# The unmasked middle key tile goes to the shared PSUM bank, and V's second weight block is requested in quarters

**Trace summary.** One profiled execution on the slowest core, in us unless ns is written; L12 is line 12 of the kernel. 1 busy time (PEld: TensorE's weight loads), 2 busy tenths in 40 slices (PEclk: granted clock), 3 DMA queues, 4 the chain that ended last, 5 costly groups with the idle time before them and its releaser, 6 DMA issues.

```text
span 1095.8 us, 19327 instructions; the slowest of 8 cores (1091.8 to 1095.8 us)
## 1 busy us (share of the span) xinstructions
PE 1023.7 (93%) x6284; PEld 537.9 (49%) x6284; DVE 744.8 (68%) x1286; ACT 442.7 (40%) x737; POOL 204.8 (19%) x222
## 2 busy tenths in 40 slices
PE   0899999999999999999998888888888899999998
PEld 0455444444444444444443466666666644444443
DVE  2783344488888763596788599999999666662212
ACT  1785333333333332211111699999999600000000
POOL 0012000000000000001000366666667500000000
PEclk9999999999999999999999899999999999999999
DMA  8987889854858857837300122554227273226322
GB/s 164 284 273 139 160 171 211 174 139 119 220 155 200 210 142 186 187 132 140 130 22 0 40 78 79 137 174 117 41 80 116 40 235 53 39 39 213 113 77 77
DMA packets 57381, 145.35 MB, mean 133 GB/s; under 512 B 21698, under 2 KB 25794, under 8 KB 53314
## 3 DMA queue, kind: packets, MB, share of 16 engines
q1 hardware_dynamic: 45858, 103.19, 30.8%
q0 software_dynamic: 11424, 40.90, 21.8%
HBM read 147.21 MB, written 26.21 MB: 158 GB/s over the span
## 4 chain that ended last, share of the span: by engine, by line
PE 60%; DVE 16%; issue 8%; DMA 8%; ACT 7%; DVEq 1%; POOL 0%; ACTq 0%; SPq 0%; POOLq 0%
PE ps L482 27%; PE ps L678 10%; PE ps L584 10%; PE ps L473 6%; DVE RW L946 5%; ACT RW L781 4%; DMA RC<-rrT 2%; DMA RW<-wqkv 2%; DVE RB L872 2%; DVE tmp L870 2%; DVE tmp L869 2%; PE ps L553 2%; ACT sq L781 2%; DMA RC<-sinT 2%; DMA ffhbm<-stg 1%
## 5 line engine op out<-in xcount | busy, mean ns | idle before, releaser
L482 PE MATMUL ps<-RA,RW 128*128 128x512 bf16 x1536 | 333.9, 380 | 2.3 <-ACT sq L748 2.3
L482 PEld LDWEIGHTS ps<-RA,RW 128*128 128x128 bf16 x1536 | 150.6, 98 | 185.0 <-issue 5.0
L473 PE MATMUL ps<-RW,RA 128*128 128x512 bf16 x1024 | 228.4, 383 | 0.0
L946 DVE TENSOR_SCALAR_CACHE_REDUCE RW<-ps 128x1152 f32<-128x1152 f32 x128 | 173.7, 1357 | 16.3 <-PE ps L556 10.1
L473 PEld LDWEIGHTS ps<-RW,RA 128*128 128x128 bf16 x1024 | 100.5, 99 | 119.7 <-issue 5.4
L553 PE MATMUL ps<-RB,RC 128*128 128x512 bf16 (+1 forms) x384 | 100.6, 326 | 36.3 <-DVE RW L946 36.3
L436 POOL TENSOR_SCALAR RW<-RW,rinv 128x1152 bf16<-128x1152 bf16 x86 | 105.2, 1223 | 130.9 <-DVE rinv L960 130.8
L890 DVE TENSOR_TENSOR ps<-ps,sq 128x512 f32<-128x512 f32 x90 | 62.6, 697 | 78.1 <-ACT sq L748 78.1
L584 PE MATMUL ps<-RB,RC 128*128 128x512 bf16 x512 | 111.2, 379 | 0.0
L781 ACT ACTIVATE RW<-RW,negm 128x1152 bf16<-128x1152 f32 x86 | 108.5, 1262 | 0.5 <-DVE RW L946 0.4
L745 ACT ACTIVATE RB<-ps,qkw_s 128x512 bf16<-128x512 f32 x64 | 44.0, 688 | 139.0 <-PE ps L482 136.1
(11 more groups left out here) (110 smaller groups left out, 1155.3 us busy)
## 6 DMA issues: line engine op xcount, KB each, us to landing
RW<-wqkv POOLq DMA_DIRECT2D x48, 512.0 KB, 12.8
RB<-x_all SPq DMA_DIRECT2D x16, 1024.0 KB, 7.6
RB<-wfT SPq DMA_DIRECT2D x22, 512.0 KB, 7.3
RB<-rrT SPq DMA_DIRECT2D x22, 512.0 KB, 9.5
RB<-wo POOLq DMA_DIRECT2D x16, 512.0 KB, 5.4
RA<-x_all SPq DMA_DIRECT2D x8, 1024.0 KB, 10.1
y<-sq SPq DMA_DIRECT2D x32, 256.0 KB, 2.1
ffhbm<-stg SPq DMA_DIRECT2D x14, 512.0 KB, 10.0
```

Source lines behind the costliest of these rows:

```text
L473: m = e.matmul(vbank(g), xlnT(d, 128 * t, 128), wslot(b)[:, 512 * d:512 * (d + 1)], start=(d == 0), stop=(d == 15))
L482: m = e.matmul(bank(g % 3), wslot(b)[:, 512 * d + 128 * hh:512 * d + 128 * (hh + 1)], xlnT(d, tok, 512), start=(d == 0), stop=(d == 15))
L946: e.tensor_scalar(out=sm(i), in0=scores(i), scalar1=-1.0, scalar2=None, op0=ALU.mult, op1=ALU.min, accum_out=negm[:, i % 4:i % 4 + 1]).the ...
```

**Timings so far.**

| what | value |
|---|---|
| time, median of 3 | 1094.22 us |
| profiled execution: time; span | 1097.34 us; 1095.8 us |
| TensorE busy | 1023.7 us (93%) |
| VectorE busy | 744.8 us (68%) |
| TensorE waiting for L946 | 36.3 us, 124 times, longest 6.1 |
| L946, 128 passes | 173.7 us, 1357 ns each; idle before them 16.3 us |
| key tables (8 loads) and V's second block | issued from 441.23 us on |
| GpSimd's late feed-forward loads | 479.37 and 499.51 us; V's third block 497.43 us |
| first pass L946 | 602.71 us |

**Computes.**

```python
x = hidden                                   # (1, 8192, 2048) float32
h = layernorm(x)
q, k, v = split(h @ Wqkv, 3)                 # 16 heads of 128
q, k = rope(rmsnorm(q) * qw), rope(rmsnorm(k) * kw)
mask = (qi >= ki) & (qi - ki <= 1023)
o = softmax(where(mask, q @ k.T / sqrt(128), -inf)) @ v
x = x + o @ Wo
xq = ternary(layernorm(x), 0.33, 0.5)
w  = ternary(weight, 0.2, 0.6) + rram_variation
out = x + xq @ w.T
```

**Modification.** The shared bank now holds tile 4 in every step, which has no triangular mask; tiles 0 to 3 and 5 to 8 fill the other two banks, with both masks added in the wide part. Since the columns of a step are in another order, the transposes look up each tile's place. Besides, the four quarters of weight block 10 are asked for after 2, 5, 8 and 11 groups of V's block 9, and not all at its start.

```diff
+    def place(n, l):
+        if n % 2 == 0:
+            return 8 if l == 4 else l - (l > 4)
+        return 0 if l == 4 else l + (l < 4)
...
-                    if 6 <= b <= 8 and k:
-                        e.wait_ge(pj_mm, BLOCKS[b - 2][2] + 3 * k)
+                    if (6 <= b <= 8 and k) or b == 10:
+                        e.wait_ge(pj_mm, BLOCKS[b - 2][2] + 3 * k + (2 if b == 10 else 0))
...
-                    base, l0 = (0, 0) if n % 2 == 0 else (1408, 1)
-                    s_part(n, base, l0, l0 + 4)
-                    s_part(n, base, l0 + 4, l0 + 8)
+                    if n % 2 == 0:
+                        s_part(n, 0, 0, 4)
+                        s_part(n, -128, 5, 9)
+                    else:
+                        s_part(n, 1536, 0, 4)
+                        s_part(n, 1408, 5, 9)
...
-                        s_part(n, 0, 8, 9).then_inc(s_mm, 1)
+                        s_part(n, 512, 4, 5).then_inc(s_mm, 1)
...
-                        s_part(n, 1408, 0, 1).then_inc(s_mm, 1)
+                        s_part(n, 896, 4, 5).then_inc(s_mm, 1)
...
-                                m = e.transpose(psb[:, o:o + 128], prob(n)[:, 128 * l:128 * (l + 1)], ident[:])
+                                b = 128 * place(n, l)
+                                m = e.transpose(psb[:, o:o + 128], prob(n)[:, b:b + 128], ident[:])
```

**Effect.** The kernel now needs 0.61% less time.

The changed kernel takes 1087.65 us against 1094.22 us before: the ratio is 0.9939, 95% interval 0.9925 to 0.9954, 6.6 us less. The forecast was 1092.3 us, range 1088 to 1095.5.

What follows compares the result with a forecast made beforehand. The prediction took two nearly tied chains to bound the attention loop, and late loads to bound VectorE before it. It summed 1094.2 - 1.5 - 0.4 = 1092.3 us, range 1088 to 1095.5.

Steps and rivals of the forecast that it cites:

- second chain: Attention loop, over two steps through wide part, transposes and copy L953: 3.97 us, keeps the mask matmul, holds every other step.
- first chain: Attention loop, score pass to last score tile to next pass: 1.98 us, from which the change takes about 0.06 us.
- Its last term: Attention loop, end of the two-step chain: from copy L953 at 762.54 to the pass at 763.18.
- the lead: VectorE before attention: some 4.5 us won at the key tables, swallowed by the 7.61 us wait for a feed-forward load.
- VectorE's wait of 1.85 us for a store: VectorE ahead of attention: up to 1.85 us of this wait may be saved, and attention begins that much earlier.
- The slower course that it feared: GpSimd's queue: the last quarter delays feed-forward loads and the store, attention starts 4 us later, 1098 us; chance of slower 0.10.
- the loop's term: Attention loop, 128 steps: a gain of 0 to 1 us, not 7 us; 0.4 us in the sum.
- the quarters' 1.5 us: Before attention: quartered weights leave the DMA to the key tables, so attention starts earlier; 1.5 us in the sum.

**Why the prediction was wrong.**

**The main cause of the gain.** The kernel became 6.6 us faster because one 128-column mask matmul left the chain that sets the step of attention: VectorE's pass over the scores, TensorE's last score tile in the bank that two steps share, the next pass. That chain went from 1.98 to 1.92 us, the mean step from 1.990 to 1.943 us; in the profiled executions the stretch from the first of the 128 passes to the last took 262.1 us before and 255.7 us after, 6.4 us less. With that one matmul put back behind TensorE's wait for the pass, and all else as changed, the kernel took 1094.47 us against 1094.55 before; with two of them 1099.9 us. The tile's move without the quartered weights gave 1088.84 us. Core 0 has no mask on tile 0, so before it had the matmul in the chain in every second step only; its mean step fell half as much, from 1.963 to 1.939 us.

**The step that failed: the second chain's length.** The forecast saw this first chain, priced the matmul at 0.06 us and the loop at 128 times that (it wrote 7 us; the product is 7.7), and then threw it away: a second chain, over two steps, also took 3.97 us and would keep every other step where it was. That chain runs from a pass through the last tile, TensorE's wide part (the eight score tiles written ahead) and transposes, and VectorE's copy of the transposed tiles to the pass after the next. Its last term, 0.64 us from the copy's start to the next pass, was mis-sized: in the row it was read from, it was not the chain's own time, since the pass at its end was waiting for the first chain as well. In the changed kernel it is 0.55 us, and two steps take 3.87 us, where the first chain alone would take 3.84. So the loop, which got 0.4 us in the forecast's sum, gave 6.4. Two chains that end at the same instruction share their last wait; measuring one of them up to the common end gives both the same length, whatever slack one of them has.

**What hid the slack.** Between the copy and the pass VectorE makes a reciprocal, recorded with 0.15 us. The forecast took the stretch as it stood, with that record in it in full: at 763.18 us, where its second chain ended, the pass starts 0.17 us after the reciprocal's start, 0.02 us behind the end of its record, so that VectorE looks busy to the last. In the changed kernel the pass starts 0.07 us after the reciprocal's start, with 0.08 us of its record still to run. The kernel before had this shorter gap too, in 2 passes of the 126 that follow a reciprocal (50 in the changed kernel); the forecast overlooked them. The first two lines below are one of them; the third is the reciprocal ahead of the pass at 763.18:

```profile
685.47 0.15 DVE L960 RECIPROCAL rinv<-rowsum 128x1 f32<-128x1 f32 x1
685.53 1.34 DVE L946 TENSOR_SCALAR_CACHE_REDUCE RW<-ps 128x1152 f32<-128x1152 f32 x1
...
763.01 0.15 DVE L960 RECIPROCAL rinv<-rowsum 128x1 f32<-128x1 f32 x1
```

The Trainium skill, Perfetto Trace Analysis, section "DVE / Act Engine Instruction (TENSOR_ADD, Activation, etc)", says that a record of VectorE runs until its writes are acknowledged, while the next instruction may begin fetching once the earlier one has finished executing. The trace agrees in that two records overlap, with 0.07 us from start to start against 0.15 us of record; the write's acknowledgement itself shows in no run here.

**The second chain was real, only shorter.** In the changed kernel it is now the limit of almost every other step: its copy waits 0.11 us for the transposes, 0.06 before. With two more mask matmuls in the wide part, none behind the wait, the copy waited 0.22 us, the mean step went from 1.943 to 1.991 us, and the kernel back to 1094.36 us (1094.9 before, on the same chip). So the gain is as large as this chain's slack allowed, about 0.10 us in two steps.

**The quarters: no gain that can be measured.** The forecast gave 1.5 us to the other half of the change, the request of V's second weight block in four quarters, which should let the key tables land earlier. With the quarters alone the kernel took 1095.22 us against 1094.55 before, ratio 0.9997 to 1.0018. The forecast was right that the lead would be lost at the late feed-forward weights. The wait for the key tables, 11.30 us before, was gone, and VectorE went on at 449.5 us instead of 460.1, where the forecast had reckoned with about 455; but one of 6.26 us for the first of those weights was new: GpSimd asked for them at 477.74 us, right behind the last quarter, hardly earlier than before (479.37 us), while VectorE came to them some 10 us earlier. One of 9.36 us for the next followed, after a load that GpSimd asks for behind V's third block (494.49 us), at a moment that TensorE sets. VectorE's wait of 1.85 us for a store, which the forecast hoped to save, stayed too: 1.86 us. The slower course that it feared, attention 4 us later, did not show: the first pass came at 602.43 us, before at 602.71.

**The range.** Its lower end, 1088 us, missed the time by 0.35 us. The near tie of the two chains left the loop's term open between 0 and 7 us; the forecast gave it 0 to 1. The miss is small in the time, but it is the loop's term that was wrong: the quarters' 1.5 us, which did not come, hid part of it.

**What to carry to other kernels.**

When two chains tie in a profile, take the length of each from parts that only it goes through, and look for the smallest gap ever seen between its last two instructions: that gap, not the one in the row at hand, is the nearest to the chain's own. Here the profile of the kernel before held it, twice. In a loop in which one engine may write a shared bank only after another has read it, put behind that wait the piece with the fewest instructions, if that chain is the one that sets the step, and let everything that needs a second pass (masks, corrections) lie in banks that are written ahead. A transfer that lands earlier is worth nothing if the engine that needed it stops next at a transfer whose request is tied to something else: follow the engine to its last wait before counting the lead.

**What the runs showed of the hardware.**

A 128x1 reciprocal on VectorE is recorded with 0.15 us, but the next instruction's record can begin 0.07 us after its start; so the sum of durations overstates this chain by 0.08 us. A 128-column matmul, recorded with 0.22 us by itself, cost 0.05 us a step each time one was put behind the wait (1.943, 1.990 and 2.042 us with none, one and two). Only the second of these two prices is the matmul's alone: with none behind the wait, the other chain already set almost every other step.
